# Twenty result buffers instead of eight in a two-layer expert kernel, placed over memory of the first layer

## The chip, the cores and the metric

The kernel runs on one core of one Trainium2 chip. The metric is the device time of one execution in microseconds (us); several runs are given by their median. The engines are named as in the profile: PE (matrix products; PEld is its weight load), DVE (vector), ACT (scalar), POOL (GpSimd), SP (the engine that issues most DMAs).

## What is computed

4096 tokens (32 sequences of 128, 128 features) pass two layers. Cut to what matters:

```python
# layer 0: attention with modulated linears, then 16 gated experts for q, k, v and the output
x = x + L0_ffn(L0_cond(x))
# layer 1: conditioning (norms, embeddings, small MLPs), then 8 experts, the best 2 of each token
y = L1_cond(x)
top_w, top_i = top_k(softmax(y @ router_w.T), 2)          # weights made to sum to 1
h   = silu(y @ w_gate[e].T) * (y @ w_up[e].T)             # HID = 256
out = sum over the token's two experts of weight * (h @ w_down[e].T)
x = x + out
```

## The kernel before

**Stages.** The tokens are cut into 8 blocks of 512. Every engine has its own instruction list, written out by one counter `g` that runs from `FIRST` to `END`; a helper such as `tile_at(g, offset)` says which piece of work is due on an engine at that `g`. Semaphores order the engines among each other, and each engine runs its own list in order.

**Layer 0.** For each of 128 pairs (block, expert), `spread` multiplies a one-hot matrix `sel` with the gate weights, DVE scales the input into `z`, ACT rounds it to `zh` (`round_z`), POOL subtracts to `zl` (`split_z`, L1948), and PE projects both (`project_lo` is L620). `z`, `zh`, `zl` are rings of three buffers of 128x512, and `sel` is [48, 16, 128]; none of them is read after layer 0.

**Layer 1.** The blocks fall in two groups of four. For a block, `sort` (L1991, POOL) scatters each token's row twice, by expert, into a table in HBM: 8 indirect DMAs per block. A group has 39 tiles (`MTILES`) of 128 sorted rows, 78 tiles in all, t = 0 to 77. The first group's tiles run beside the conditioning and the sorting of the second group's blocks; the second group's tiles run alone. For a tile t:

1. SP loads the rows into `xs` (L2074), a ring of ten; it waits for `weighed` of tile t - 10.
2. PE turns them (L536); ACT rounds to `xh` (L1850), DVE makes `xl` (L1479); PE makes gate and up (L850 to L853).
3. ACT applies Silu (`sg`, L1856); DVE multiplies (`hp`, L1493); PE turns (L536); ACT rounds to `hh` (L1862), DVE makes `hl` (L1501).
4. `tile_down` (PE, L873 to L878) makes the result in PSUM bank 4 and raises `downed`. It waits for `weighed` of tile t - 1, since there is one such bank.
5. `result` (ACT, L1868) waits for `downed`, and from t = `RES_RING` on for `res_written` of the buffer that it is about to fill; it scales by the token's weight into `res[t % RES_RING]` and raises `weighed`.
6. `spread_results` (POOL, L2002) waits for `dest_made` and `weighed` and scatters that buffer by rows into the table `planes` with an indirect DMA, which raises `res_written[t % RES_RING]` by 16 when it has landed.

One semaphore `res_written` belongs to each buffer. A wait that an engine issues by itself, not with an instruction, shows at L65 (the helper `Once`, which also leaves out a wait that the engine has already passed).

**The end.** `load_parts` (SP, L2085) waits for all `res_written` semaphores of a group's last tiles, then loads the sums' two parts; DVE adds them to `x1` (L1509), and SP stores.

**Order on ACT within one `g`:** `tile_rounded` (tile g), `silu` (g - 1), `hidden_rounded` (g - 2), `result` (g - 3), then the conditioning's steps. POOL's list at one `g` has `pathway`, `rows`, `sort`, the fetches for the conditioning, then `spread_results`.

**Memory.** `region` reserves three stretches of SBUF in which tensors of layer 0 and of layer 1 are laid over one another (`at`, `several`); other tensors (`whole`) have memory of their own. `res` lies in the region "outputs".

Of the kernel before, what the change touches and what calls it, by code (L numbers as in the profile page):

```python
# [7 lines left out]
F32R = mybir.dt.float32r  # L8
# [6 lines left out]
P = 128  # L15
# [3 lines left out]
BLK = TILES * P  # L19
# [3 lines left out]
E0 = 16  # L23
# [6 lines left out]
PAD_ROWS = 2 * MTILES * P  # L30
ROW = P + 2
XS_RING = 10
RES_RING = 8
RING = 3
QH = 4
LO = 32
# [107 lines left out]
def build_program(nc, ins, out):  # L144
    with ExitStack() as ctx:
        build(nc, ins, out, ctx)


def build(nc, ins, out, ctx):
    def semaphore(name):  # L150
        return ctx.enter_context(nc.semaphore(name))
# [5 lines left out]
    def whole(name, shape, dt=F32):  # L157
        return ctx.enter_context(nc.sbuf_tensor(name, shape, dt))[:]

    region = {name: nc.bump_sbuf(4 * words)[0] for name, words in  # L160
              (("heads", 11712), ("projections", 14976), ("outputs", 9296))}
    at_word, end_word = {}, {"heads": 11712, "projections": 14976, "outputs": 9296}

    def placed(where, layer, name, shape, dt=F32):
        words = 1
        for n in shape[1:]:
            words *= n
        first = at_word.get((where, layer), 0)
        at_word[where, layer] = first + -(-words // 8) * 8
        assert at_word[where, layer] <= end_word[where], (where, name)  # L170
        byte = region[where] + 4 * first
        return nc.alloc_sbuf_tensor_at(f"{name}_l{layer}", shape, dt, offset=byte)[:], byte

    def at(where, layer, name, shape, dt=F32):
        return placed(where, layer, name, shape, dt)[0]

    def several(n, where, layer, name, shape, dt=F32):
        return [at(where, layer, f"{name}{k}", shape, dt) for k in range(n)]
# [4 lines left out]
    const = whole("const", [P, 272])  # L183
    ident, ones, iota = const[:, 0:128], const[:, 128:256], const[:, 256:272]
    sel_raw = whole("sel_raw", [LO + E0, E0])
    sel = whole("sel", [LO + E0, E0, P], F32R)
    x1 = whole("x1", [P, NBATCH, P])
    p0 = whole("p0", [P, 298])
    aw = whole("aw", [P, 6])
# [1 line left out]
    tabs_raw = whole("tabs_raw", [LO + 8, 3, P])  # L191
    idval = whole("idval", [LO + 8, 1])
    tok_ids = whole("tok_ids", [P, NBATCH], I32)
    z = [whole(f"z{k}", [P, BLK]) for k in range(3)]
    zh = [whole(f"zh{k}", [P, BLK], F32R) for k in range(RING)]
    zl = [whole(f"zl{k}", [P, BLK], F32R) for k in range(RING)]
    terms = [whole(f"terms{k}", [P, P, E0 // 2 + 1]) for k in range(2)]
    wT = [whole(f"wT{k}", [LO + E0, BLK], F32R) for k in range(2)]
    style = whole("style", [P, 2, NBATCH])
    norms = whole("norms", [P, 80])  # L200

    H, J, O = "heads", "projections", "outputs"
    wqkv = [at(J, 0, f"wqkv{h}", [P, E0, 3, P], F32R) for h in ("hi", "lo")]
    x0T = several(3, J, 0, "x0T", [P, BLK])
    lg = tiles_of(bank[7][:, 0:128])[:, :, 0:E0 + 1]
# [127 lines left out]
    hp = several(2, O, 1, "hp", [P, HID])  # L333
    hh = several(2, O, 1, "hh", [P, HID], F32R)
    hl = several(2, O, 1, "hl", [P, HID], F32R)
    res = several(RES_RING, O, 1, "res", [P, P])
    dest = at(O, 1, "dest", [P, 2 * MTILES], U32)
    parts = several(GROUP, O, 1, "parts", [P, 2, TILES, P])

# [14 lines left out]
    xs_loaded = [semaphore(f"xs_loaded{k}") for k in range(XS_RING)]  # L354
    res_written = [semaphore(f"res_written{k}") for k in range(RES_RING)]
    parts_loaded = [semaphore(f"parts_loaded{k}") for k in range(GROUP)]
# [1224 lines left out]
    def _(e):  # L1581
# [282 lines left out]
        def result(t):  # L1864
            w.wait_ge(*downed.at(t, "t"))
            if t >= RES_RING:
                w.wait_ge(res_written[t % RES_RING], 16 * (t // RES_RING))
            e.activation(res[t % RES_RING], bank[4][:, 0:P], ACT.Copy, bias=0.0,  # L1868
                         scale=xs[t % XS_RING][:, P + 1:P + 2]).then_inc(*weighed.up(t, "t"))
# [57 lines left out]
    def _(e):  # L1927
# [71 lines left out]
        def spread_results(t):  # L1999
            w.wait_ge(*dest_made.at(t, "t"))  # L2000
            w.wait_ge(*weighed.at(t, "t"))
            e.indirect_dma_start(planes, bass.IndirectOffsetOnAxis(ap=dest[:, t:t + 1], axis=0),  # L2002
                                 res[t % RES_RING], None).then_inc(res_written[t % RES_RING], 16)

# [216 lines left out]
```

## Time and profile before

| | us |
|---|---|
| median of 3 runs | 997.67 |
| the three runs | 997.67, 1000.87, 995.19 |
| the profiled execution, whole | 1001.01 |
| its span, first to last instruction | 999.2 |

The profiled execution is 1.81 us longer than its span (start and end), and 3.34 us longer than the median, so it is a usual execution near the upper end of the three. Busy shares of the span: PE 81%, DVE 72%, ACT 55%, POOL 53%. They are averages over stages with different limits, so the views by stage come first. In the rows, "idle before" is the time for which the engine did nothing ahead of an instruction, and the name behind the arrow is what ended it; "remote" is a semaphore's rise that the profile could not tie to an instruction, and "issue" is a wait for nothing that the profile shows. Ends of matrix products are modelled.

### The profile page before, as it was taken

What the parts mean: (1) busy time and instruction counts of PE and PEld (TensorE: products, weight loads), DVE (VectorE), ACT (ScalarE), POOL (GpSimd) and SP (SyncE); (2) the same over time, 40 slices, a digit from 0 to 9 for tenths busy, and PEclk for the clock granted to TensorE, in tenths of its full rate; (3) what the DMA queues carried; (4) which work ended last, traced back from release to release, by engine and by line L of the source; (5) the groups of instructions that cost most, each with busy time, mean ns of one, the idle gap of its engine ahead of it and who ended that gap; (6) DMA issues with size and microseconds to landing.
All of it is one profiled execution on the core that took longest, in us unless ns stands there. A gap on an engine that the chain in (4) does not pass through costs nothing.

```text
span 999.2 us, 13771 instructions
## 1 busy us (share of the span) xinstructions
PE 805.8 (81%) x3525; PEld 569.5 (57%) x3525; DVE 717.7 (72%) x1980; ACT 551.5 (55%) x1555; POOL 530.1 (53%) x472
## 2 busy tenths in 40 slices
PE   2122897999999999999999999878785867769992
PEld 1011564667667667676676766545353645658781
DVE  5798878888989898897566776886754644535763
ACT  4523334567576667765755666867342543436661
POOL 2537385683854938649344451664527354355551
PEclk9999998999999999999999999778568778779996
DMA  3499959910000000000000001310122111125324
GB/s 115 136 220 148 102 82 143 143 16 1 11 1 1 1 1 1 14 1 1 11 18 1 21 26 44 129 41 26 44 59 60 30 46 49 42 61 150 108 70 142
DMA packets 71472, 57.84 MB, mean 58 GB/s; under 512 B 5500, under 2 KB 64964, under 8 KB 71268
## 3 DMA queue, kind: packets, MB, share of 16 engines
q1 hardware_dynamic: 65316, 43.38, 24.2%
q0 software_dynamic: 6080, 13.58, 4.3%
q8 instruction: 31, 0.51, 0.2%
q14 instruction: 45, 0.37, 0.1%
HBM read 27.50 MB, written 29.44 MB: 57 GB/s over the span
## 4 chain that ended last, share of the span: by engine, by line
PE 55%; DVE 18%; issue 10%; ACT 6%; POOL 5%; another core or an unknown queue 3%; DMA 1%; SPq 1%; DVEq 0%; POOLq 0%; ACTq 0%
PE bank L613 8%; PE bank L614 6%; PE bank L536 6%; PE bank L620 6%; PE bank L602 4%; POOL av_l L1942 4%; PE bank L665 2%; PE bank L873 2%; PE bank L667 2%; PE bank L666 2%; PE bank L874 2%; PE bank L850 2%; PE bank L853 2%; PE bank L851 2%
## 5 line engine op out<-in xcount | busy, mean ns | idle before, releaser
L1948 POOL TENSOR_TENSOR zl<-z,zh 128x512 fp32r<-128x512 f32 x128 | 171.0, 1337 | 196.2 <-ACT zh L1703 196.1
L1753 ACT ACTIVATE terms<-bank,w_out_l 128x128 f32<-128x128 f32 x512 | 163.1, 492 | 84.1 <-PE bank L667 79.3
L613 PE MATMUL bank<-zh,wqkvhi_l 128*128 128x512 f32 x384 | 166.4, 433 | 0.3 <-ACT qT_l L1712 0.3
L1942 POOL TENSOR_TENSOR av_l<-sc_l,kd_l 128x512 f32<-128x512 f32 x124 | 150.3, 1236 | 27.1 <-ACT sc_l L1648 23.9
L614 PE MATMUL bank<-zh,wqkvlo_l 128*128 128x512 f32 x384 | 153.3, 399 | 0.0
L1169 DVE TENSOR_TENSOR z<-x0T_l,bank 128x512 f32<-128x512 f32 x128 | 87.2, 681 | 55.4 <-PE bank L602 53.5
L2002 POOL DMA_INDIRECT planes<-res_l,dest_l x78 | 76.0, 975 | 93.8 <-DVE dest_l L1485 43.4
L620 PE MATMUL bank<-zl,wqkvhi_l 128*128 128x512 f32 x384 | 112.9, 403 | 0.1
L1703 ACT ACTIVATE zh<-z 128x512 fp32r<-128x512 f32 x128 | 84.6, 661 | 31.0 <-PE bank L620 15.6
L613 PEld LDWEIGHTS bank<-zh,wqkvhi_l 128*128 128x128 f32 x384 | 73.1, 190 | 42.1 <-issue 29.4
L1045 DVE TENSOR_REDUCE osum_l<-av_l 128x32 f32<-128x512 f32 x128 | 82.7, 677 | 12.0 <-POOL av_l L1942 11.8
L602 PE MATMUL bank<-wT,sel 48*128 48x512 f32 x128 | 65.3, 510 | 27.8 <-DVE z L1169 26.6
L1991 POOL DMA_INDIRECT sorted<-yx_l,pos_l x64 | 63.1, 986 | 41.6 <-DVE yx_l L1394 24.5
L620 PEld LDWEIGHTS bank<-zl,wqkvhi_l 128*128 128x128 f32 x384 | 72.6, 192 | 16.4 <-POOL zl L1948 0.8
L614 PEld LDWEIGHTS bank<-zh,wqkvlo_l 128*128 128x128 f32 x384 | 73.7, 192 | 11.5 <-issue 0.5
L602 PEld LDWEIGHTS bank<-wT,sel 48*128 48x128 f32 x128 | 24.0, 187 | 76.9 <-issue 39.7
L1479 DVE TENSOR_TENSOR xl_l<-bank,xh_l 128x128 fp32r<-128x128 f32 x78 | 22.7, 291 | 59.6 <-ACT xh_l L1850 47.1
L998 DVE TENSOR_TENSOR prod_l<-kk_l 128x1152 f32<-128x1152 f32 x32 | 62.7, 1960 | 1.7 <-ACT kk_l L1623 1.1
L665 PE MATMUL bank<-wohi_l,oh_l 128*128 128x512 f32 x128 | 63.0, 493 | 0.7 <-issue 0.7
L873 PE MATMUL bank<-wff_l,hh_l 128*128 x156 | 48.8, 327 | 17.3 <-issue 16.4
L1868 ACT ACTIVATE res_l<-bank,xs_l 128x128 f32<-128x128 f32 x78 | 28.8, 369 | 47.3 <-PE bank L878 21.1
L1493 DVE TENSOR_TENSOR hp_l<-sg_l,bank 128x256 f32<-128x256 f32 x78 | 32.5, 416 | 28.3 <-issue 14.3
(287 smaller groups left out, 1886.8 us busy)
## 6 DMA issues: line engine op xcount, KB each, us to landing
sorted<-zero_row SPq DMA_DIRECT2D x2, 8775.0 KB, 68.5
xs_l<-sorted SPq DMA_DIRECT2D x78, 65.0 KB
parts_l<-planes SPq DMA_DIRECT2D x16, 256.0 KB
w_raw<-in_w_ff SPq DMA_DIRECT2D x8, 384.0 KB, 3.9
qT_l<-in_w_qkv SPq DMA_DIRECT2D x12, 192.0 KB, 2.5
xT_l<-in_xT SPq DMA_DIRECT2D x8, 256.0 KB, 4.6
x<-in_x_tok SPq DMA_DIRECT2D x1, 2048.0 KB, 10.1
out<-x SPq DMA_DIRECT2D x8, 256.0 KB
```

The source lines that it names most:

```text
L602: e.matmul(bank[3], sel[:, k, :], wT[b % 2], start=True, stop=True).then_inc(*spread_made.up(n, "z"))
L613: e.matmul(bank[i], wqkv[0][:, k, i, :], zh[n % RING], start=k == 0, stop=False)
L614: e.matmul(bank[i], wqkv[1][:, k, i, :], zh[n % RING], start=False, stop=False)
L620: ins_ = e.matmul(bank[i], wqkv[0][:, k, i, :], zl[n % RING], start=False, stop=k == E0 - 1)
L665: e.matmul(ob, hi, wo[0][:, es, :], start=True, stop=False)
L1045: e.tensor_reduce(osum[:, j, HD * h0:HD * (h0 + QH)].rearrange("p (h d) -> p h d", d=HD), av[n % 4].rearrange("p (h d s) -> p h d s", s=HE ...
L1169: e.tensor_tensor(z[n % 3], x0T[b % 3], bank[3], ALU.mult).then_inc(*z_made.up(n, "z"))
L1703: e.activation(zh[n % RING], z[n % 3], ACT.Copy).then_inc(*z_rounded.up(n, "z"))
L1753: e.activation(terms[four // 2][:, :, n % 8], ob[:, col(i)], ACT.Copy, bias=0.0, scale=w_out[b % 2][:, j, n:n + 1]).then_inc(*out_act.up(b ...
L1942: e.tensor_tensor(dst, p, v, ALU.mult).then_inc(*av_made.up(av_count(b, n)[0], "av"))
L1948: e.tensor_tensor(zl[n % RING], z[n % 3], zh[n % RING].bitcast(F32), ALU.subtract).then_inc(*z_split.up(n, "z"))
L2002: e.indirect_dma_start(planes, bass.IndirectOffsetOnAxis(ap=dest[:, t:t + 1], axis=0), res[t % RES_RING], None).then_inc(res_written[t % R ...
```

## The change

The ring `RES_RING` grows from 8 buffers to 20. The 20 buffers (2560 words per partition) lie in a new region "rings" of 6656 words, which also holds `z`, `zh`, `zl` and `sel` of layer 0; these had memory of their own before. By the order of placing, `res` covers the three `z` and the first two `zh`. The region "outputs" keeps its size, so `dest` and `parts` move down in it. There is one `res_written` semaphore for each buffer, so there are 12 more; `result` waits for its buffer from t = 20 on instead of t = 8; `load_parts` waits for 20 semaphores instead of 8. No line of the engines' lists changes.

```diff
-RES_RING = 8
+RES_RING = 20
@@
-    region = {name: nc.bump_sbuf(4 * words)[0] for name, words in
-              (("heads", 11712), ("projections", 14976), ("outputs", 9296))}
-    at_word, end_word = {}, {"heads": 11712, "projections": 14976, "outputs": 9296}
+    end_word = {"heads": 11712, "projections": 14976, "outputs": 9296, "rings": 6656}
+    region = {name: nc.bump_sbuf(4 * words)[0] for name, words in end_word.items()}
+    at_word = {}
@@
-    sel = whole("sel", [LO + E0, E0, P], F32R)
@@
-    z = [whole(f"z{k}", [P, BLK]) for k in range(3)]
-    zh = [whole(f"zh{k}", [P, BLK], F32R) for k in range(RING)]
-    zl = [whole(f"zl{k}", [P, BLK], F32R) for k in range(RING)]
@@
-    H, J, O = "heads", "projections", "outputs"
+    H, J, O, R = "heads", "projections", "outputs", "rings"
+    z = several(3, R, 0, "z", [P, BLK])
+    zh = several(RING, R, 0, "zh", [P, BLK], F32R)
+    zl = several(RING, R, 0, "zl", [P, BLK], F32R)
+    sel = at(R, 0, "sel", [LO + E0, E0, P], F32R)
@@
-    res = several(RES_RING, O, 1, "res", [P, P])
+    res = several(RES_RING, R, 1, "res", [P, P])
```

## Rows read from the trace of the kernel before

**Rows 1.** Busy time by stage: us, busy of each engine, clock, DMA share, GB/s.
```profile
735.00:907.00 172.00, 128.59 (x636) 97.83 (x637) 85.50 (x420) 73.04 (x220) 77.07 (x81) 0.79 0.17 49
907.00:985.00 78.00, 71.79 (x460) 58.57 (x459) 47.02 (x157) 46.42 (x151) 39.77 (x41) 0.97 0.36 103
```

**Rows 2.** Line L1868 on ACT: durations, starts, what ended its idle time (us, times).
```profile
L1868 ACT ACTIVATE res_l<-bank,xs_l x78: 362/368/418, 748.4 to 980.9; 128x128 f32<-128x128 f32 x78
...
  PE bank L878: 21.1, 49
  remote: 19.5, 4
  issue: 6.7, 20
```

**Rows 3.** Timeline of ACT, tile 3: start, us, line, what, idle before.
```profile
763.82 0.38 ACT L1862 ACTIVATE hh_l<-bank 128x256 fp32r<-128x256 f32 x1 [1.04 <-remote]
772.27 0.37 ACT L1868 ACTIVATE res_l<-bank,xs_l 128x128 f32<-128x128 f32 x1 [8.06 <-remote]
```

**Rows 4.** Timeline of PE, tile 3's last product and tile 4's first.
```profile
759.11 0.39 PE L878 MATMUL bank<-wff_l,hl_l 128*128 x2
...
772.88 0.47 PE L873 MATMUL bank<-wff_l,hh_l 128*128 x1 [7.41 <-issue]
```

**Rows 5.** Timeline of ACT, the results of tiles 18, 19 and 27.
```profile
845.34 0.37 ACT L1868 ACTIVATE res_l<-bank,xs_l 128x128 f32<-128x128 f32 x1 [5.08 <-remote]
...
851.14 0.37 ACT L1868 ACTIVATE res_l<-bank,xs_l 128x128 f32<-128x128 f32 x1 [1.07 <-remote]
...
885.12 0.37 ACT L1868 ACTIVATE res_l<-bank,xs_l 128x128 f32<-128x128 f32 x1 [5.27 <-remote]
```

**Rows 6.** Timeline of PE, the last products of tiles 18 and 27.
```profile
840.26 0.39 PE L878 MATMUL bank<-wff_l,hl_l 128*128 x2
...
875.94 0.39 PE L878 MATMUL bank<-wff_l,hl_l 128*128 x2
```

**Rows 7.** ACT's own waits (L65) in 839.8 to 845.4: duration ns, first and last start.
```profile
L65 ACTq EVENT_SEMAPHORE  x1: 17/17/17, 839.9 to 839.9; - x1
```

**Rows 8.** ACT's own waits (L65) in 879.4 to 885.2.
```profile
L65 ACTq EVENT_SEMAPHORE  x1: 17/17/17, 879.5 to 879.5; - x1
```

**Rows 9.** Timeline of POOL, the scatters of tiles 10, 19 and 65.
```profile
808.69 0.97 POOL L2002 DMA_INDIRECT planes<-res_l,dest_l  x1 [0.30 <-issue]
...
852.28 0.97 POOL L2002 DMA_INDIRECT planes<-res_l,dest_l  x1 [1.99 <-ACT res_l L1868]
...
960.44 0.96 POOL L2002 DMA_INDIRECT planes<-res_l,dest_l  x1 [1.24 <-DVE dest_l L1485]
```

**Rows 10.** Timeline of ACT, the result of tile 73.
```profile
973.60 0.37 ACT L1868 ACTIVATE res_l<-bank,xs_l 128x128 f32<-128x128 f32 x1 [0.32 <-PE bank L878]
```

**Rows 11.** The chain that ended last, in order of time: start, us, what.
```profile
982.39 2.24 DMA planes<-res_l,dest_l
...
984.66 0.03 SPq L65
...
984.72 0.03 SPq L65
...
984.78 0.03 SPq L65
...
984.85 0.38 SPq L2085
...
987.47 6.01 DMA parts_l<-planes
```

**Rows 12.** Line L2002 on POOL: durations in ns, least, median, most.
```profile
L2002 POOL DMA_INDIRECT planes<-res_l,dest_l x78: 956/961/1219, 755.8 to 982.4; - x78
```

**Rows 13.** Line L620 on PE: durations, first and last start.
```profile
L620 PE MATMUL bank<-zl,wqkvhi_l x384: 387/389/791, 107.7 to 619.8; 128*128 128x512 f32 x192
```

**Rows 14.** SP's own waits (L65) in 740 to 985.
```profile
L65 SPq EVENT_SEMAPHORE  x11: 13/28/57, 888.9 to 984.8; - x11
```

## The prediction

> **What bounds the kernel now.** I read the stretches by stage first, because the ring of results is in use only from 748.4 on [rows 2]. From 907 to 985 the second group's tiles run alone: PE is busy for 71.79 of 78 us at a clock share of 0.97, ACT for 46.42 and POOL for 39.77, so PE sets the pace [rows 1]. From 735 to 907 PE is busy for 128.59 of 172 us at a clock share of 0.79, so 43 us stand there without PE [rows 1]. If the ring of eight costs anything, it is in those 43 us.
>
> Next I read what ended ACT's idle time ahead of the results, line L1868. There are three kinds: 21.1 us in 49 waits for the product itself, 6.7 us in 20 small ones that the profile puts down to nothing, and 19.5 us in only 4 waits marked "remote" [rows 2]. No wait is put down to a scatter. The four are where a short ring might hide: 8.06 us [rows 3] and 5.08, 1.07 and 5.27 us [rows 5], which make 19.48. By count along the timeline they are the results of tiles 3, 18, 19 and 27.
>
> **Tile 3** settles what such a wait is. With eight buffers, the results of tiles 0 to 7 wait for no buffer: in the code they wait for `downed` alone. Yet tile 3's result started at 772.27, although its last product began at 759.11 and took 0.39 [rows 3, 4], so it stood 12.77 us behind the modelled end of the only thing that it waits for. PE's next `tile_down` followed at 772.88, since it waits for that result [rows 4]. So there is a long delay between PE's product and ACT's start that no buffer can cause. The Trainium skill (Perfetto Trace Analysis, Tensor Engine Instruction) says that a matmul's end in the profile is estimated, and that its semaphore is raised only once PSUM has acknowledged the writes; by that rule too, a late rise can stand behind a product that the profile shows as long done.
>
> **Tiles 18 and 27** look the same. Their last products began at 840.26 and 875.94 with 0.39 each [rows 6], and the results came 4.69 and 8.79 us after those ends [rows 5]. These two do have a wait for a buffer. `result` has two waits, and one of them is issued by itself ahead of the instruction: between `hidden_rounded` and `result` it is the only one. It shows once in each stretch, at 839.9 and 879.5, for 17 ns [rows 7, 8]. I read that as passed at that time, because the same line shows the start of SP's wait at 984.66, right behind a landing at 984.63 (982.39 + 2.24) and not before it [rows 11]. So the buffers were free 5.4 and 5.6 us before the results started, and the rest of the wait was for PE's signal.
>
> **Age of the buffers.** A second check needs no reading of waits. Tile 18 fills the buffer of tile 10, whose scatter was issued at 808.69, which is 36.65 us earlier; tile 27 fills that of tile 19, issued at 852.28, 32.84 us earlier [rows 5, 9]. In the second group the shortest distance of the 70 is tile 73's: 973.60 against 960.44 for tile 65, 13.16 us [rows 9, 10]. A scatter landed 2.24 us after its issue where the profile shows a landing, at the end [rows 11]. The least slack is therefore 13.16 - 2.24 = 10.9 us. The DMA share is 0.17 in the first group's stretch and 0.36 in the second's [rows 1], so the earlier scatters had no fuller queues than the one that I measure by.
>
> **The change part by part.**
>
> Removed: ACT's waits for a buffer at t = 8 to 19, 12 of them. Each took 17 ns [rows 7, 8], together 0.2 us, spread over a stretch in which ACT is busy for 73 of 172 us [rows 1]. Bounds: 0 if each is hidden behind the wait for the product, 0.2 us gained if none is; and up to 5.08 + 1.07 = 6.15 us if, against the reading above, tiles 18 and 19 waited for their buffers. Tile 27 keeps a wait, for tile 7's buffer instead of tile 19's; with its 5.27 us the upper bound is 11.42. I take 0, nearest to rows 7 and 8.
>
> Added on SP: 12 more semaphores to wait for in `load_parts`, once per group. In the end's chain the waits come in steps of 0.06 us (984.66, 984.72, 984.78), then the load is issued at 984.85 [rows 11]. Each single wait took at most 57 ns [rows 14]. Queued behind them on SP are, in the first case, the loads of the second group's tiles, and in the second case the last loads of parts, on which DVE's additions and the stores wait. If all 12 stood behind the last landing, that is 12 x 0.06 = 0.7 us on the path, and as much at the first place, where ten `xs` buffers of rows loaded ahead cover it. I take 0: the waits go by buffer number, and the last tile, 77, has number 77 mod 20 = 17 with two behind it, as it has 77 mod 8 = 5 with two behind it now. All others are passed before the landing. Bounds 0 and 0.7 us lost.
>
> Moved: the results now lie over `z` and part of `zh`. That needs no wait, because the last projection that uses `zl` (made from `z` and `zh`) began at 619.8 [rows 13] and the first result at 748.4 [rows 2], 128.6 us later. The results, `dest` and `parts` are the same shapes at other addresses, and so are the constants; no row of this trace tells two addresses apart, and I put 0 on it. What POOL does stays: 78 scatters at 961 ns, in the same place of its list [rows 12]. They are issued when POOL's list comes to them and not when a buffer is free, so more buffers start no transfer earlier.
>
> Sum: 0 - 0 + 0 = 0 against the profiled execution, 1001.01 us (span 999.2 and 1.81 around it). On the median of the three runs that is 997.67 us, which I forecast as 997.7.
>
> **The rivals.**
>
> **A: the ring was the wait (faster).** If the "remote" waits of tiles 18, 19 and 27 are landings of scatters, they go. The whole of each lies on the path, because `tile_down` of the next tile waits for the result: 11.42 us, so 997.67 - 11.42 = 986.3. For it: all three are tiles that wait for a buffer, and no instruction is named as their end. Against it: tile 3 has the longest such wait and no buffer to wait for [rows 3]; a landing would have to take 33 to 37 us instead of 2.24 [rows 5, 9, 11]; and what is then late next would still be PE's signal. The Trainium skill (SBUF — State Buffer, SBUF: two separate sides) warns that POOL can be kept from writing its DMAs' descriptors while a DVE operation holds their shared port, and gives about 620 ns alone against 3100 overlapped; by that ratio of 5 the landing would take an estimated 11.2 us, still below the 13.16 us after which a buffer is used again. The trace speaks against the rule here: the longest of the 78 scatters took 1219 ns on POOL against 961 in the middle [rows 12].
>
> **B: the same unexplained waits fall otherwise (slower).** The place is the first group's stretch, 735 to 907; the mechanism is a PE signal that reaches ACT late, which holds the result and with it the next `tile_down`, as with tiles 3 and 27. The four cost 1.07 to 8.06 us each [rows 3, 5]. The change shifts ACT's list by 12 waits just where they occur, and one more of the size of tile 27's costs 5.27 us: 1002.9; of the size of tile 3's, 1005.7. It decides as soon as one more wait of over 5 us stands in that stretch. For it: the waits have no fixed place that I can derive. Against it: the shift is 17 ns per tile, and the runs with the same waits agree within 5.7 us.
>
> **C: the change doesn't do what it says.** If the memory were still in use at the first result, the change would need a wait that it doesn't have; 128.6 us lie between [rows 2, 13]. It gives 997.7 as well and gets no chance of its own.
>
> **How the numbers follow.** No change: 0.80, with 995.2 to 1000.9 (the three runs) as its own range, which takes in the 0.2 and 0.7 us of the bounds. A: 0.08. B turned round (one such wait fewer, 5.27 us, 992.4): 0.03. B: 0.09. The measurement of this kernel can tell about 0.5% (5 us) from no change. So faster by more is 0.08 + 0.03 = 0.11, slower by more 0.09, within it 0.80. The range goes from one wait of tile 27's size fewer, 992.4, to one more, 1003.0 (997.67 + 5.27, rounded up); A and the longer form of B lie outside, some 0.15 together with the tails.
>
> **What the profile after would show.** Right: the results' idle time still has a few waits of over 1 us marked "remote" in 735 to 907, some of them at tiles below 20, where no buffer is waited for any more; 907 to 985 is as long as now; the landing of the last scatter to the first load of parts takes 0.2 us again. Wrong: the remote waits of tiles 8 to 19 and of tile 27 are gone and the stretch 735 to 907 is about 11 us shorter (A); or it is over 5 us longer with one more such wait (B); or 0.9 us instead of 0.2 stand between landing and load.

## The result and the profile after

The changed kernel takes 1002.41 us (median of 42 runs) beside 999.79 us for the kernel before (42 runs): a ratio of 1.0025 with a 95% interval from 1.0014 to 1.0035. So it is no change by the bound of 0.5%, and inside the range of 992.4 to 1003.0. The small loss is real all the same: its interval leaves out 1.000, and it came again in a second comparison, 1.0035 (1.0015 to 1.0055). The profiled execution took 1003.87 us, its span 1002.0.

Line L1868 on ACT, the results, as in [rows 2]:

```profile
L1868 ACT ACTIVATE res_l<-bank,xs_l x78: 367/368/418, 751.4 to 984.8; 128x128 f32<-128x128 f32 x78
its engine sat idle before it (us, times) until:
  PE bank L878: 22.0, 55
  remote: 20.2, 4
  issue: 6.1, 15
```

Four "remote" waits stand there again: 20.2 us against 19.5. The timeline of ACT has them, in the order of start, length, line and idle time, beside [rows 3, 5]:

```profile
774.61 0.37 ACT L1868 ACTIVATE res_l<-bank,xs_l 128x128 f32<-128x128 f32 x1 [6.67 <-remote]
...
817.24 0.37 ACT L1868 ACTIVATE res_l<-bank,xs_l 128x128 f32<-128x128 f32 x1 [1.79 <-remote]
...
849.25 0.37 ACT L1868 ACTIVATE res_l<-bank,xs_l 128x128 f32<-128x128 f32 x1 [6.50 <-remote]
...
888.57 0.37 ACT L1868 ACTIVATE res_l<-bank,xs_l 128x128 f32<-128x128 f32 x1 [5.22 <-remote]
```

By count they are tiles 3, 11, 18 and 27; before they were 3, 18, 19 and 27. With twenty buffers the first three wait for no buffer at all, and the one at tile 18 has even grown, from 5.08 to 6.50 us. For tile 3, the timeline of PE shows the same gap as [rows 4]: the product was there at 762.13 + 0.39, and the result began 12.09 us later.

```profile
762.13 0.39 PE L878 MATMUL bank<-wff_l,hl_l 128*128 x2
775.22 0.47 PE L873 MATMUL bank<-wff_l,hh_l 128*128 x1 [6.02 <-ACT res_l L1868]
```

The stretch from the first result to the 39th, by engine (length, then busy time of PE, PEld, DVE, ACT and POOL, clock, DMA share, GB/s), first of before, then of after:

```profile
748.40:907.40 159.00, 116.38 (x599) 89.70 (x600) 77.18 (x368) 69.13 (x207) 77.47 (x81) 0.81 0.17 49
```
```profile
751.40:910.50 159.10, 117.42 (x599) 91.35 (x600) 77.19 (x368) 69.02 (x207) 77.40 (x81) 0.80 0.17 49
```

159.0 against 159.1 us: nothing moved in the first group's stretch. The end is the same too, in the chain that ended last of after, beside [rows 11]: the last scatter takes 2.23 us, then three waits of SP follow before the load, 0.20 us in all (988.51 to 988.71), although SP now waits for 20 semaphores.

```profile
986.28 2.23 DMA planes<-res_l,dest_l
...
988.52 0.03 SPq L65
...
988.59 0.03 SPq L65
...
988.64 0.03 SPq L65
...
988.71 0.38 SPq L2085
```

So the 2.8 us between the two spans are older than the ring's first use: the first result already starts 3.0 us later (751.4 against 748.4). The last projection of layer 0 starts 2.9 us later, at 622.7 against 619.8 [rows 13], and the projections themselves are longer:

```profile
L613 PE MATMUL bank<-zh_l,wqkvhi_l x384: 388/397/798, 104.3 to 621.1; 128*128 128x512 f32 x192
L620 PE MATMUL bank<-zl_l,wqkvhi_l x384: 387/396/794, 107.7 to 622.7; 128*128 128x512 f32 x192
```

The median of L620 is 396 ns where it was 389 [rows 13], that of L613 397 where it was 393:

```profile
L613 PE MATMUL bank<-zh,wqkvhi_l x384: 387/393/796, 104.2 to 618.2; 128*128 128x512 f32 x192
```

A single profile proves little here: in the profiles below the last projection starts anywhere from 618.9 to 623.1. That is why the placing and the count were tried one by one.

### The profile page after: what moved, and what is told of

Same layout as the page of the kernel before. It is cut to its first block, busy times and chain, and to the rows that moved or that the text cites. A ratio compares the mean times of both kernels' runs of the same rounds, so it can differ in the third digit from the quotient of the medians.

```text
span 1002.0 us, 13771 instructions
## 1 busy us (share of the span) xinstructions
PE 814.3 (81%) x3525; PEld 574.0 (57%) x3525; DVE 716.9 (72%) x1980; ACT 551.6 (55%) x1555; POOL 529.5 (53%) x472
## 4 chain that ended last, share of the span: by engine, by line
PE 62%; DVE 16%; issue 8%; POOL 5%; ACT 5%; another core or an unknown queue 3%; DMA 1%; SPq 1%; DVEq 0%; POOLq 0%; ACTq 0%
PE bank L613 9%; PE bank L614 7%; PE bank L620 7%; PE bank L536 6%; PE bank L602 4%; POOL av_l L1942 4%; PE bank L665 2%; PE bank L667 2%; PE bank L666 2%; PE bank L853 2%; PE bank L873 2%; PE bank L850 2%; PE bank L874 2%; PE bank L878 2%
## 5 line engine op out<-in xcount | busy, mean ns | idle before, releaser
L1948 POOL TENSOR_TENSOR zl_l<-z_l,zh_l 128x512 fp32r<-128x512 f32 x128 | 169.9, 1328 | 199.8 <-ACT zh_l L1703 199.6
L613 PE MATMUL bank<-zh_l,wqkvhi_l 128*128 128x512 f32 x384 | 168.5, 439 | 0.3 <-ACT qT_l L1712 0.3
L1942 POOL TENSOR_TENSOR av_l<-sc_l,kd_l 128x512 f32<-128x512 f32 x124 | 150.1, 1233 | 27.1 <-ACT sc_l L1648 23.9
L614 PE MATMUL bank<-zh_l,wqkvlo_l 128*128 128x512 f32 x384 | 154.4, 402 | 0.0
L1169 DVE TENSOR_TENSOR z_l<-x0T_l,bank 128x512 f32<-128x512 f32 x128 | 87.1, 681 | 58.3 <-PE bank L602 56.9
L2002 POOL DMA_INDIRECT planes<-res_l,dest_l x78 | 76.3, 978 | 94.4 <-DVE dest_l L1485 46.1
L620 PE MATMUL bank<-zl_l,wqkvhi_l 128*128 128x512 f32 x384 | 113.8, 405 | 0.0
L1703 ACT ACTIVATE zh_l<-z_l 128x512 fp32r<-128x512 f32 x128 | 84.4, 659 | 30.9 <-PE bank L620 15.4
L613 PEld LDWEIGHTS bank<-zh_l,wqkvhi_l 128*128 128x128 f32 x384 | 73.7, 192 | 43.2 <-issue 29.6
L602 PE MATMUL bank<-wT,sel_l 48*128 48x512 f32 x128 | 65.2, 509 | 26.9 <-DVE z_l L1169 26.2
L620 PEld LDWEIGHTS bank<-zl_l,wqkvhi_l 128*128 128x128 f32 x384 | 72.1, 191 | 17.3 <-issue 0.7
L614 PEld LDWEIGHTS bank<-zh_l,wqkvlo_l 128*128 128x128 f32 x384 | 74.4, 194 | 11.9 <-issue 0.5
L1868 ACT ACTIVATE res_l<-bank,xs_l 128x128 f32<-128x128 f32 x78 | 28.9, 370 | 48.4 <-PE bank L878 22.0
```

The lines of the kernel that those rows point to most:

```text
L602: e.matmul(bank[3], sel[:, k, :], wT[b % 2], start=True, stop=True).then_inc(*spread_made.up(n, "z"))
L613: e.matmul(bank[i], wqkv[0][:, k, i, :], zh[n % RING], start=k == 0, stop=False)
L614: e.matmul(bank[i], wqkv[1][:, k, i, :], zh[n % RING], start=False, stop=False)
L620: ins_ = e.matmul(bank[i], wqkv[0][:, k, i, :], zl[n % RING], start=False, stop=k == E0 - 1)
L1169: e.tensor_tensor(z[n % 3], x0T[b % 3], bank[3], ALU.mult).then_inc(*z_made.up(n, "z"))
L1703: e.activation(zh[n % RING], z[n % 3], ACT.Copy).then_inc(*z_rounded.up(n, "z"))
```

## The experiments

Ratios are to the kernel before, run beside each, with 95% intervals.

**The count and the placing apart.** One kernel takes only the placing, one only the count:

```diff
 # e1: after.py with
+RES_RING = 8
 # e2: before.py with RES_RING = 20 and
+    region["rings"], end_word["rings"] = nc.sbuf_base, 4608
+    whole("ring_space", [P, 4608])          # where z, zh, zl lay
+    z = several(3, "rings", 0, "z", [P, BLK])      # zh, zl likewise; sel stays
+    hole = at(O, 1, "hole", [P, 8 * P])            # dest and parts stay
+    res = several(RES_RING, "rings", 1, "res", [P, P])
```

> The new placing alone: eight buffers, but in the region with z, zh, zl and sel, as in the changed kernel. My theory (the count of buffers does nothing; the changed kernel's 2.5 us, ratio 1.0025, come with the new addresses, and its trace is already 2.9 us behind at the end of layer 0, before the first result): ratio to before 1.0025, between 1.001 and 1.004, with the delay in layer 0. Rival 1 (the larger ring costs it): 1.000. Rival 2 (it is neither and the executions merely scatter): 1.000 as well.

> The count alone: twenty buffers over z and zh, but z, zh, zl, sel and every other tensor of the kernel before keep their addresses (parts and dest too). My theory: ratio 1.000, between 0.999 and 1.001; remote waits of the results again some 20 us in all, some of them at tiles below 20. Rival 1 (the ring costs it): 1.0025. Rival A of the prediction (the remote waits of tiles 18, 19 and 27 were landings): 0.989, without those waits.

Measured: the placing alone 1.0011 (0.9993 to 1.003), the count alone 1.0009 (0.9989 to 1.003). Neither interval tells 1.000 from 1.0025, so the times alone didn't separate my theory from rival 1. The profiles did for rival A: with twenty buffers the remote waits are 22.7 us.

```profile
L1871 ACT ACTIVATE res_l<-bank,xs_l x78: 367/368/415, 749.6 to 986.2; 128x128 f32<-128x128 f32 x78
its engine sat idle before it (us, times) until:
  remote: 22.7, 5
```

**Fewer buffers.** If eight were too few, three should hurt; and one must.

```diff
-RES_RING = 8
+RES_RING = 3        # e3; 1 in e4
```

> Three buffers instead of eight, nothing else moved. My theory, by replaying the trace of before with a landing 2.24 us after each scatter's issue: the least slack of a result is 1.69 us (tile 76), so no result waits for a buffer; ratio 1.000, between 0.998 and 1.002, remote waits again about 20 us. Rival A (landings take over 30 us in the first group): tiles there would wait for scatters 8 to 15 us old instead of over 30, so nearly every result of the sorting stretches would wait; over 30 us more, ratio 1.03 or above.

> One buffer instead of eight: each result waits for the landing of the one before it, so that this wait is really there to be seen and priced. My theory: a result, 1.12 us to the scatter's issue, 2.24 us to its landing and about 0.3 us back make a period of some 3.7 us in the second group instead of 1.88: 39 x 1.8 = 71 us more there, and 10 to 40 us in the first group, where the tiles are 4 us apart; 1080 to 1110 us in all. The wait then shows behind a named scatter or as remote at each result of the second group. If landings took over 30 us in the sorting stretches (rival A), the first group alone would be over 200 us longer.

Three buffers: 1.0021 (0.9995 to 1.0046), not told apart from no change, and far from the 1.03 of rival A. The replay of the expectation missed in one point: two waits, of 1.5 us together (tiles 44 and 47), are now put down to a scatter, though it had left every tile some slack.

```profile
L1869 ACT ACTIVATE res_l<-bank,xs_l x78: 367/367/413, 747.3 to 982.2; 128x128 f32<-128x128 f32 x78
its engine sat idle before it (us, times) until:
  PE bank L879: 20.5, 52
  remote: 15.6, 4
  issue: 11.7, 16
  DMA planes<-res_l,dest_l: 1.5, 2
```

One buffer: 1092.38 us, 1.0915 (1.0877 to 1.0953), within the 1080 to 1110 expected. Now a wait for a buffer can be seen, and the profile does name it:

```profile
L1869 ACT ACTIVATE res_l<-bank,xs_l x78: 362/368/369, 743.8 to 1070.6; 128x128 f32<-128x128 f32 x78
its engine sat idle before it (us, times) until:
  DMA planes<-res_l,dest_l: 181.8, 69
  remote: 16.7, 3
  PE bank L879: 1.4, 4
```

A wait of a result for a landing reads "DMA planes", 69 times here. The "remote" ones are something else, and stay at 16.7 us. With one buffer each result waits for the landing before it, and no two successive scatters of this run start more than 10.2 us apart, so landings of 30 us in the sorting stretches don't exist. The trace also keeps the rises of `res_written`: where all 16 steps of a landing are recorded, in 69 of the 78, it took 2.22 to 4.40 us from the issue, 2.24 in the middle. The longer ones are what the replay with 2.24 us for all of them left out.

**What the remote waits are.** They fall where POOL's list has one scatter after another: `sort` issues two per step, the fetches and `spread_results` come between. One kernel (e5) halves their number: it leaves out the scatters of each token's second expert, so it does not compute the layer. The other (e6) spreads the same scatters over twice as many steps:

```diff
 # e5
-            for k in range(2):
+            for k in range(1):        # the waits for rows_written halved; the sum takes the first part twice
 # e6
-            for j in range(TILES):
-                cond_due(g, SORT + j, lambda b: sort(b, j))
+            for n in range(2 * TILES):
+                cond_due(g, SORT + n, lambda b: sort(b, n // 2, (n % 2,)) if b >= GROUP
+                         else sort(b, n) if n < TILES else 0)
```

> Layer 1's sort issues one scatter per tile of rows instead of two (32 instead of 64 on POOL); the second expert of each token is left out, and the final addition takes the first expert's part twice. Eight buffers as before. My theory (the remote waits of the results are PE signals that arrive late while POOL issues scatters one after another in the sorting stretches): the remote waits fall from some 20 us to under 8, and 735 to 907 is 10 to 30 us shorter, ratio 0.97 to 0.99. Rival (they have nothing to do with POOL's scatters, as a stall of ACT itself): the same waits, some 20 us, at tiles 3, 18 and 27, ratio 1.000.

> For the second group's four blocks, the eight scatters of a block are issued one per step over eight steps instead of two per step over four. Same work, same bytes, eight buffers. My theory: POOL's runs of scatters get gaps, so the late signals shrink; remote waits under 12 us and ratio 0.98 to 0.995. If it is the number of scatters and not their succession that delays the signals, 0.998 to 1.002; if the later last scatter delays the second group's first tile, over 1.005.

Half the scatters: 973.35 us, ratio 0.9738 (0.9696 to 0.9781), remote waits 5.2 us. The same scatters in shorter runs: 988.88 us, 0.9905 (0.9873 to 0.9936), which beats both kernels. First e5's line L1868, then e6's:

```profile
  PE bank L878: 22.2, 57
  remote: 5.2, 3
```
```profile
  PE bank L878: 23.2, 49
  remote: 8.0, 3
```

The stretch from the first result to the 39th is 140.4 us in e5 and 148.6 in e6, against 159.0, with nearly the same work of PE in it. That is 18.6 and 10.4 us of the 28.1 and 12.7 us by which their spans are shorter; 8.2 and 2.5 us are won before the first result. These are e5's row and e6's:

```profile
740.20:880.60 140.40, 118.14 (x600) 91.80 (x600) 77.74 (x374) 69.41 (x206) 61.63 (x65) 0.82 0.17 48
```
```profile
745.80:894.40 148.60, 119.69 (x600) 92.65 (x600) 77.84 (x374) 69.13 (x207) 77.03 (x81) 0.82 0.19 53
```

POOL's timeline shows what became shorter. Before, eleven scatters follow one another from 798.45 to 812.2, 0.3 us apart. In their time falls the product of tile 11: its modelled end is 804.84, its result starts at 814.34. The last of the scatters:

```profile
807.42 0.97 POOL L1991 DMA_INDIRECT sorted<-yx_l,pos_l  x1 [0.31 <-issue]
808.69 0.97 POOL L2002 DMA_INDIRECT planes<-res_l,dest_l  x1 [0.30 <-issue]
809.97 0.97 POOL L1991 DMA_INDIRECT sorted<-yx_l,pos_l  x1 [0.30 <-issue]
811.25 0.97 POOL L1991 DMA_INDIRECT sorted<-yx_l,pos_l  x1 [0.31 <-issue]
```

In e6 the run of the same block breaks off after seven, because the next scatter of results is not ready yet; tile 11's result now starts 4.3 us behind its product instead of 9.5:

```profile
796.47 0.97 POOL L2002 DMA_INDIRECT planes<-res_l,dest_l  x1 [0.30 <-issue]
797.75 0.97 POOL L1991 DMA_INDIRECT sorted<-yx_l,pos_l  x1 [0.31 <-issue]
801.88 0.97 POOL L2002 DMA_INDIRECT planes<-res_l,dest_l  x1 [3.16 <-ACT res_l L1868]
```

Tile 3 of the kernel before stands in the longest run, 15 indirect DMAs (scatters and fetches) of which these are the first and the last; its result came at 772.27:

```profile
753.17 1.05 POOL L1991 DMA_INDIRECT sorted<-yx_l,pos_l  x1 [0.15 <-issue]
...
771.25 0.97 POOL L1991 DMA_INDIRECT sorted<-yx_l,pos_l  x1 [0.30 <-issue]
```

Over tiles 3, 11, 18 and 27 of the kernel before, e5 and e6, the delay goes with the length of the run in which the product falls: 12.8 us with 15 in a row, 8.8 to 9.5 with eleven, 4.7 with eight, 2.9 to 4.3 with seven, 2.0 with five. Each of these results starts within 2.1 us of the run's end (which by itself says little, since the next scatter of results can be waiting for just this result).

So the long runs of indirect DMAs cause the late starts; the rival, that they have nothing to do with POOL's scatters, falls. The trace also tells what is late. It keeps the rises of `downed`: in the kernel before they stand at 772.24, 845.31, 851.12 and 885.10 for tiles 3, 18, 19 and 27, and each result starts 0.02 to 0.03 us behind its rise. So PE's signal rises late, and ACT takes it up at once. Since the ends of products are modelled, the trace doesn't tell whether the product itself or its signal alone is held; whether POOL's issuing or the packets do it was not tried. Both stay open.

**The 0.25%.** The changed kernel again:

> The changed kernel itself on another chip or at another time, beside the kernel before, to see whether its 1.0025 comes again: my theory (an effect of under 0.3% that the count of buffers doesn't cause) 1.001 to 1.004; if the first figure was chance, 0.999 to 1.001. Remote waits again near 20 us, some at tiles below 20.

1002.70 us, 1.0035 (1.0015 to 1.0055). By then one sign had turned up in all profiles: the medians of L613 and L620 were 393 and 389 ns wherever `z`, `zh` and `zl` had their old addresses, and 397 and 396 wherever they had the new ones. The new ones lie 64 bytes past a multiple of 128. One kernel puts that right in the changed kernel, one puts it wrong in the kernel before:

```diff
 # e8: after.py with the region of the rings first
+    end_word = {"rings": 6656, "heads": 11712, "projections": 14976, "outputs": 9296}
 # e9: before.py with sel_raw (64 bytes) behind zl instead of ahead of sel
```

> The changed kernel, but with the region of the rings ahead of the three others, so that z, zh and zl start at multiples of 128 bytes again (before: 196480, 202624, 208768; changed: 160448, 166592, 172736, each 64 past a multiple; here 16512, 22656, 28800). Twenty buffers. My theory now (the changed kernel's 0.3% is the projections reading zh and zl from addresses 64 bytes off: their medians are 393 and 389 ns in every profile with the old placing, 397 and 396 in every one with the new): medians back at 393 and 389, ratio to before 0.999 to 1.001. Rival (the new place itself or another tensor's address): medians 397 and 396 and 1.0025 to 1.0035.

> The kernel before with eight buffers, where only sel_raw (64 bytes) is laid behind zl instead of ahead of sel, so that sel, x1 and all up to zl move down by 64 bytes: z, zh and zl then start 64 bytes past a multiple of 128. My theory: medians of L613 and L620 at 397 and 396 ns, ratio to before 1.002 to 1.004, with nothing of the change in it. Rival: 393 and 389 ns and 1.000.

> Twenty buffers with every other tensor of the kernel before at its old address, once more (the first time 1.0009 with an interval from 0.9989 to 1.003). My theory: 1.000, between 0.999 and 1.001, medians of the projections 393 and 389 ns. If the count costs what the changed kernel lost: 1.0025 to 1.0035 at those same medians.

The medians of the products turn as expected, in both directions, but for 2 ns of L620 in e9: first e8, then e9.

```profile
L613 PE MATMUL bank<-zh_l,wqkvhi_l x384: 387/393/796, 104.2 to 618.6; 128*128 128x512 f32 x192
L620 PE MATMUL bank<-zl_l,wqkvhi_l x384: 387/389/791, 107.7 to 620.2; 128*128 128x512 f32 x192
```
```profile
L613 PE MATMUL bank<-zh,wqkvhi_l x384: 388/398/798, 104.7 to 619.8; 128*128 128x512 f32 x192
L620 PE MATMUL bank<-zl,wqkvhi_l x384: 388/394/801, 107.8 to 621.5; 128*128 128x512 f32 x192
```

The times lean the same way, but they don't separate the two. Twenty buffers with old offsets: 1.0006 (0.9983 to 1.0029) in e8, 1.0008 (0.9988 to 1.0027) in e10, 1.0009 in e2. Shifted: 1.0024 (1.0002 to 1.0046) in e9, with eight buffers and nothing of the change; 1.0025 and 1.0035 for the changed kernel; 1.0011 in e1. The three buffers of e3, with old offsets, stand at 1.0021.

In size it could fit. By the medians, 384 products of L613 by 4 ns and 384 of L620 by 7 ns would be 4.2 us of PE. But a sum of time goes by the mean, and the means (view by lines) differ less: from the eight profiles with old offsets to the four with new ones, L613 grew by 3.3 ns, L620 by 1.8, and L614, which reads `zh` too, by 1.3, which makes 2.4 us. Their ranges overlap: L613 has 433 to 438 ns against 437 to 439, L620 398 to 405 against 400 to 405.

That the medians lengthen with the new offset is shown, in twelve profiles; `z` and `sel` shift together with `zh` and `zl` in each of them. That this is the 0.25% is a reading that fits, not shown: the intervals of e8 and e9 overlap, e1's takes in 1.000, and e3's takes in 1.0025. Nor do e2, e8 and e10 rule out a small cost of the count itself, as their intervals reach from 0.9983 to 1.003.

## Why the prediction came out as it did

- **The ring was not the wait.** This held: remote waits at tiles below 20, 159 us as before for the first group (156.3 to 162.5 in the other kernels with the old sorting and at least three buffers, so the 0.1 us is partly luck), 0.2 us behind the last landing. The second group took 74.3 us from the 39th result to the last instead of 73.5; those other kernels lie between 73.5 and 74.8. The age of the buffers decided it: with eight buffers the least age was 13.16 us against landings of 2.22 to 4.40 us in e4, and even three buffers cost nothing that could be told from no change. That "remote" is no landing was read rightly, and e4 shows how a landing would have looked; that it is PE's signal, the rises of `downed` show.
- **Removed 0, added on SP 0.** Both held as far as the runs can tell; SP's waits behind the landing are the same three.
- **Moved: this step missed.** I put 0 on the new addresses, since no row of before told two addresses apart, and left no bound for it. It is the only term for which the runs show any cost: the projections that read `zh` and `zl` grew by 4 and 7 ns in the median and by some 2.4 us in all, and the kernel by 2.5 us (1.4 to 3.5). That the one makes the other is likely, not shown. The row on which I could have set a bound was there: [rows 13], 384 products, where one hundredth of 389 ns already makes 1.5 us.
- **Rival A** fell with tiles 3, 11 and 18. So did the landing of 11.2 us that was estimated beside it from the Trainium skill (SBUF — State Buffer, SBUF: two separate sides): the completely recorded landings of e4 took at most 4.40 us. The ratio of 5 was a loose use besides, as that section of the Trainium skill tells of a DMA that is blocked until the DVE operation ends, and not of a proportional slowdown.
- **Rival B** forecast a loss through more of the same waits. The loss came, at half its size, but by another way: those waits summed to 20.2 instead of 19.5 us. The waits themselves do scatter from profile to profile, 15.6 to 23.9 us in the kernels with three or more buffers and the old order of sorting, so a difference of 0.7 us tells nothing.
- **The number.** 997.7 rests on the median of 3 runs; over 42 runs the kernel before has 999.79, so 2.1 of the 4.7 us between forecast and result are the base and not the change. The range to 1003.0 held by 0.6 us, with room that was meant for rival B; the own range of "no change", 995.2 to 1000.9, did not hold.

## What to carry over

Before a ring is made longer, take each buffer's age when it is filled again and the time that its transfer takes: where the first is many times the second, further buffers buy nothing. A wait without a named end is tested best on an instruction of the same kind that can't have the suspected cause (here the first tiles, which wait for no buffer). And a move in memory is not free until it is shown to be: look at what reads the tensor most often, give the move a bound, and keep the offset it had where that costs nothing.

## What the runs showed of the hardware that was not expected

- Long runs of indirect DMAs on POOL delay PE's signals to ACT, seen at tile 3, whose result waits for PE alone: in the kernel before, with 15 in a row a result began 12.8 us behind its product's modelled end, with eleven 8.8 to 9.5, with eight 4.7. With shorter runs (e6) the sum of such waits of the results fell from 19.5 to 8.0 us, and with half the scatters (e5) to 5.2 us. Shortening the runs alone made the kernel 0.95% faster (0.9905).
- The products that read `zl` from addresses 64 bytes past a multiple of 128 had a median of 394 to 396 ns (four profiles), at multiples 389 ns (eight); their means overlap, 400 to 405 against 398 to 405 ns.
- A landing of an indirect scatter of 128 rows took 2.24 us in the middle and up to 4.40 us (e4, the 69 that are recorded completely).
